# VectorE's small jobs at other periods of an attention step

## The diff under test

Normalise stands right behind take_output in period 0. The low parts of weights (values, keys, experts) stand one period later on VectorE; ScalarE makes their high parts at the periods of before. The constant Y_IN goes from 3 to 2, so project_o on TensorE, its addition on VectorE and the wait for it come one period earlier (in the last step at 3 in place of 4).

```diff
-OT_IN, Y_IN, SPLIT_V_IN, SPLIT_K_IN, Q_IN = 1, 3, 3, 4, 5
+OT_IN, Y_IN, SPLIT_V_IN, SPLIT_K_IN, Q_IN = 1, 2, 3, 4, 5
...
-                    if q == OT_IN and n > 0:
-                        normalise(n - 1)
...
-                    if q == SPLIT_V_IN and n + 1 < STEPS:
+                    if q == SPLIT_V_IN + 1 and n + 1 < STEPS:
                         split_v(n + 1)
-                    if q == SPLIT_K_IN and n + 2 < STEPS:
+                    if q == SPLIT_K_IN + 1 and n + 2 < STEPS:
                         split_k(n + 2)
-                    if q in EXPERTS_IN and 0 < n < 5:
-                        split_experts(2 * (n - 1) + EXPERTS_IN.index(q))
+                    if q - 1 in EXPERTS_IN and 0 < n < 5:
+                        split_experts(2 * (n - 1) + EXPERTS_IN.index(q - 1))
                     if q == 0 and n > 0:
                         take_output(n - 1)
+                        normalise(n - 1)
```

## The program it belongs to

```python
# cross attention: 16 heads of 64, the bulk of the work
q, k, v = heads(layernorm(x) @ w_q), heads(ctx @ w_k), heads(ctx @ w_v)
x = x + merge(softmax(q @ k.T * 64 ** -0.5) @ v) @ w_o
# attention of 16 heads of 16 by hyperbolic distance: softmax(-arccosh(...)) @ v
x = x + merge(softmax(-dist(q2, k2)) @ v2) @ wo.T
# 8 experts, one for each row: gelu(x @ W1[e] + b1[e]) @ W2[e] + b2[e]
x = x + expert_ffn(layernorm(x))
```

## Where the time went without the edit

| what | value |
| --- | --- |
| time, median of 3 runs | 549.79 us |
| profiled execution: its own time, its span | 556.06 us, 554.2 us |
| spans of the eight cores | 543.6 to 554.2 us |
| granted TensorE clock of the cores | 0.970 to 0.997 of full speed |
| TensorE busy | 511.9 us, 92% |
| VectorE busy | 325.4 us, 59% |
| ScalarE busy | 374.9 us, 68% |
| GpSimd busy | 309.4 us, 56% |
| one reduction for the maxima, VectorE | 1.22 us, 128 of them |
| one low part of an experts' quarter, VectorE | 1.34 us, 8 of them |
| one low part of keys' or values' weights, VectorE | 0.99 and 1.09 us, 8 of each |
| reciprocal of normalise, VectorE | 0.17 us, 7 of them |

### Its profile

How to read it: one execution, slowest core, us unless ns; L and a number is a source line. 1 busy time by engine, 2 the same in 40 slices (tenths; PEclk the granted TensorE clock), 3 DMA queues, 4 the chain that set the end, 5 groups by cost and what they waited for, 6 DMA issues and landing times.

```text
span 554.2 us, 17587 instructions; the slowest of 8 cores (543.6 to 554.2 us)
## 1 busy us (share of the span) xinstructions
PE 511.9 (92%) x7643; PEld 377.7 (68%) x7643; DVE 325.4 (59%) x427; ACT 374.9 (68%) x497; POOL 309.4 (56%) x266
## 2 busy tenths in 40 slices
PE   2988999999999999999999999999999999989997
PEld 1336777667666776667666766777777688868866
DVE  4885655567565656676556666565556544456332
ACT  3856767777777677767767776767777778734930
POOL 0706666666756666666666576666666677730000
PEclk9989999999999999999999999999999999997857
DMA  8683000000000010001000000000000000000000
GB/s 225 229 267 115 2 31 3 1 12 7 25 2 1 12 31 2 2 12 30 2 2 11 12 4 1 2 11 3 3 2 12 2 4 2 2 1 2 1 0 7
DMA packets 6126, 15.21 MB, mean 27 GB/s; under 512 B 914, under 2 KB 3490, under 8 KB 5794
## 3 DMA queue, kind: packets, MB, share of 16 engines
q1 hardware_dynamic: 6050, 14.09, 8.2%
HBM read 14.02 MB, written 0.07 MB: 25 GB/s over the span
## 4 chain that ended last, share of the span: by engine, by line
PE 72%; DVE 15%; ACT 8%; issue 3%; DMA 1%; POOL 0%; SPq 0%; ACTq 0%; DVEq 0%
PE ps L424 13%; PE ps L435 12%; PE ps L471 12%; DVE m_part L1036 6%; PE ps L492 5%; PE ps L488 5%; PE ps L446 4%; PE ps L490 4%; PE ps L463 4%; ACT p_raw L842 3%; ACT p_hi L851 3%; PE ps L507 3%; DVE v_sb L1055 2%; PE ps L759 1%; PE ps L526 1%
## 5 line engine op out<-in xcount | busy, mean ns | idle before, releaser
L1285 POOL TENSOR_TENSOR p_lo<-p_raw,p_hi 128x512 f16<-128x512 f32 x247 | 295.2, 1216 | 165.2 <-ACT p_hi L851 163.9
L1036 DVE TENSOR_REDUCE m_part<-ps 128x2 f32<-128x1024 f32 x128 | 155.1, 1220 | 84.3 <-PE ps L446 78.7
L842 ACT ACTIVATE p_raw<-ps 128x1024 f32<-128x1024 f32 x128 | 130.9, 1023 | 42.5 <-PE ps L471 32.8
L851 ACT ACTIVATE p_hi<-ps 128x1024 f16<-128x1024 f32 x128 | 131.4, 1026 | 0.0
L488 PE MATMUL ps<-v_sb,p_hi 128*128 128x65 f16 x1024 | 100.2, 192 | 0.6 <-POOL p_lo L1285 0.5
L490 PE MATMUL ps<-v_sb,p_hi 128*128 128x64 f16 x1024 | 100.2, 192 | 0.0
L492 PE MATMUL ps<-v_sb,p_lo 128*128 128x65 f16 x1024 | 100.0, 194 | 0.0
L490 PEld LDWEIGHTS ps<-v_sb,p_hi 128*128 128x128 f16 x1024 | 93.8, 97 | 5.2
L488 PEld LDWEIGHTS ps<-v_sb,p_hi 128*128 128x128 f16 x1024 | 93.9, 98 | 4.9 <-POOL p_lo L1285 0.6
L492 PEld LDWEIGHTS ps<-v_sb,p_lo 128*128 128x128 f16 x1024 | 93.8, 97 | 0.0
L435 PE MATMUL ps<-wv_hi,ctx_hi 128*128 128x128 f16 x512 | 89.4, 220 | 1.4 <-DVE k_lo L1029 1.4
(11 more groups left out here) (170 smaller groups left out, 764.0 us busy)
## 6 DMA issues: line engine op xcount, KB each, us to landing
stage<-in_ctx SPq DMA_DIRECT2D x8, 512.0 KB, 10.8
stage<-in_w SPq DMA_DIRECT2D x2, 2048.0 KB, 13.8
wqk_raw<-in_wqk SPq DMA_DIRECT2D x8, 256.0 KB, 5.4
wv_raw<-in_wv SPq DMA_DIRECT2D x8, 128.0 KB, 4.2
wo_raw<-in_wo SPq DMA_DIRECT2D x8, 128.0 KB, 2.2
aqk_T<-in_aqk SPq DMA_DIRECT2D x1, 512.0 KB, 13.9
avo_T<-in_avo SPq DMA_DIRECT2D x1, 512.0 KB, 15.4
x_sb<-in_x SPq DMA_DIRECT2D x1, 256.0 KB, 3.4
```

The costliest lines, as they stand in the source:

```text
L842: copy(p_raw[:, s:s + 2, :, :].rearrange("p k h q -> p h k q"), ps[:, first:first + 2, :].rearrange("p h (k q) -> p h k q", k=2), ACT.Exp, ...
L851: copy(p_hi[:, s:s + 2, :, :].rearrange("p k h q -> p h k q"), ps[:, first:first + 2, :].rearrange("p h (k q) -> p h k q", k=2), ACT.Exp, ...
L1036: nc.vector.tensor_reduce(m_part[:, j, t, :], ps[:, bank:bank + 2, :], AX.X, ALU.max) \
L1285: nc.gpsimd.tensor_tensor(p_lo[:, s % NP, :, :].rearrange("p h q -> p (h q)"), p_raw[:, s % NX, :, :].rearrange("p h q -> p (h q)"), p_hi[ ...
```

## Measured

Faster: a run takes 3.8% less time than it did.

The changed kernel takes 529.58 us (median of 4 runs, 529.14 to 529.97). The kernel before took 550.18 us beside it (549.68 to 550.93). The ratio is 0.9624, with a 95% interval of 0.9608 to 0.9641: 20.6 us less.

The account below looks back on a forecast made before the run. TensorE was taken to bound the attention steps, held up by VectorE. Gains of 6 + 9.6 + 3 = 18.6 us at most, less 3 us, gave 15.5 us and a forecast of 534.5 us, between 530.5 and 541.

Parts of the forecast that it names:

- the deduction: 3 us taken off the summed gain of 18.6 us, for normalisation's tight fit, ScalarE's lateness and the tail.
- normalisation's tight fit: VectorE, period 0: multiply of about 1.02 us and reciprocal of 0.17 us just fit the 1.37 us idle gap.
- ScalarE's lateness: ScalarE's order is unchanged, its expert copies still ahead of v_sb with little room; shares the 3 us taken off.
- the tail: End of the kernel, said not to change; shares the 3 us taken off.
- Normalisation: Moved from between period 1's last maxima and the transposes to period 0: 1.0 us in each of six steps, 6 us.
- The experts: VectorE's eight low parts of experts, one period later, no longer wait for ScalarE's high part: 1.2 us each, 9.6 us.
- The low parts of the weights: Keys' low parts on VectorE in six steps: the rest of 12.9 us behind m_part and v_sb, about 3 us.
- The sum of the waits: TensorE's waits for o_norm 7.0 us, the maxima's results 9.8 us, v_sb 3.1 us: 19.9 us, the most to win.
- The strongest way to the other side: TensorE with fewer pauses is granted a lower clock, taking back the gain and more, 553 us; slower had chance 0.03.

## Looking back

### Why the prediction was wrong

**The main cause of the outcome.** VectorE's small jobs held up TensorE, and moving them took 20.3 us out of the seven attention steps that hold them, 18.3 us of it pauses of TensorE. The attention runs in eight steps, 0 to 7, each of eight periods; steps 0 to 6 last 52 to 60 us each. Normalise was worth 7.5 us, the experts' low parts about 9.7 us, and the low parts of keys' and values' weights 3.2 us. With normalise alone moved the steps gained 7.5 us (the kernel took 548.08 us against 554.68 us beside it), with all low parts alone moved 12.9 us (541.0 us against the same), and the two add up to the whole within 0.1 us. The kernel with the whole change went from 550.18 to 529.58 us.

**The direction and the mechanism were right.** The prediction said that TensorE's waits for VectorE, 19.9 us in all by the trace of before, bound the change; that normalise stood between the last maxima of period 1 and the transposes; and that VectorE stood behind a high part which ScalarE made only at the end of the period, and so came late to the maxima. The last was put to the test without touching VectorE's order: with only ScalarE's high parts of the experts made one period earlier, the kernel took 543.61 us against 554.68 us, and each step with experts fell from 59.70 to 57.29 us, the same 2.4 us that separated steps with and without experts before.

**The step that failed was the deduction.** The prediction summed 6 + 9.6 + 3 = 18.6 us, called that the most, took 3 us off "for normalisation's tight fit, ScalarE's lateness and the tail", and forecast 15.5 us, 534.5 us (549.79 - 15.5 would be 534.3), with a range that began at 530.5 us. The kernel took 529.58 us, below that. Without the deduction the forecast would have been 531.2 us; the other 1.7 us up to the steps' 20.3 us are the terms below. None of the three reasons for the deduction cost anything:

- Normalisation's fit isn't tight. The prediction set 1.02 + 0.17 us against a gap of 1.37 us. In its new place the multiplication takes 0.42 to 0.43 us in six of seven steps, at a moment when GpSimd is idle, and VectorE idles another 0.70 us before the next maxima.
- ScalarE isn't late in a way that matters. Even with the output's projection back in period 3, which leaves ScalarE the least room beside the experts' copy, its copy of v_sb ended 0.5 us before VectorE used it, and the steps kept their 55.61 us (that kernel took 535.34 us against 554.95 us beside it).
- The tail was no part of the 18.6 us, which was a sum over steps 0 to 6. Nothing was to be taken off for it.

**Three terms of the sum were too small, one of them clearly.** Normalisation was counted at 1.0 us a step, because the transposes would still wait for the maxima. It gave 1.25 us, as measured with normalise alone moved: after the change the transposes start as soon as the keys' projection has ended, with no wait, as the chain of waits of the changed kernel (start us, us, what) shows at 269.00 + 1.43 = 270.43 us:

```profile
269.00 1.43 PE ps L424 x6
270.43 0.33 PE ps L519 x2
```

That is 1.5 us more in six steps. The experts gave 9.7 us for the 9.6 us of the sum. The low parts of the weights gave 3.2 us for about 3 us, and not where they were looked for: the prediction named the keys' alone, about 0.5 us in each of six steps. Steps 1 to 5 gave 0.44 us each and step 0 gave 1.0 us. There the low part of values' weights cost as well. It stands in the chain of waits of the kernel before (core 3) in step 0, beside that of keys' weights:

```profile
63.40 1.18 DVE wv_lo L1009
...
70.63 1.18 DVE wk_lo L1009
```

In step 1 of the same chain only the one for keys' weights is left. Moving the low parts of keys and values alone shortened step 0 by 0.9 to 1.0 us. In steps 1 to 6 the low part of values fell into the period of the output's projection, whose 0.86 to 1.02 us of TensorE work gave VectorE time to catch up; step 0 has no such projection. Behind the low part of values VectorE went on to the maxima without a pause in step 0, and still idled 0.20 us in step 5:

```profile
64.50 1.21 DVE L1036 TENSOR_REDUCE m_part<-ps 128x2 f32<-128x1024 f32 x1
...
360.59 1.23 DVE L1036 TENSOR_REDUCE m_part<-ps 128x2 f32<-128x1024 f32 x1 [0.20 <-PE ps L446]
```

Step 6, which has only the low part of values, gained nothing from moved low parts (56.59 us in both), which fits; no run took the projection away to prove it.

**The sum of the waits was taken as the most that could be won, and that was nearly right.** The prediction said 19.9 us at most, and the steps gained 20.3 us. In the list of waits 19.9 - 0.7 - 0.9 = 18.3 us went. In the windows of steps 0 to 6 on core 3 TensorE's idle time fell by the same 18.3 us, from 23.3 to 5.0 us, and its busy time by 2.0 us, from 382.7 to 380.7 us. So the rest lies in time that the profile counts as busy; why it fell was not followed further.

**The strongest way to the other side didn't come.** A lower clock for a TensorE with fewer pauses would have shown in the steps. The granted clock in steps 1 to 6 is 1.00 on core 3 before and after. In step 0 it is 0.97 on some cores of both kernels (54.89 us on core 1 before, 53.86 us on core 1 after, for 53.26 and 52.25 us at full clock), on five cores before and three after. Behind the steps it falls in both kernels: to 0.77 to 0.97 on the cores before, to 0.88 to 0.97 after.

### What to carry to other kernels

A job that another engine feeds belongs, on an engine that works in order, behind the point where its input is surely there and not right behind its producer; moving the producer forward did the same here. What it costs in the wrong place is not its duration but how late it makes the urgent job behind it. Such costs can be read from one trace: compare the same stretch with and without the job (59.70 and 57.29 us here), and sum the waits of the bounding engine by releaser. Once the gap and the durations have been read, take off only what a row shows, and add what each wait hides behind it; and where many small jobs move, compare step lengths and not whole times, as the length of one of steps 1 to 6 here repeats to 0.05 us and the whole time only to some us.

### What the runs showed of the hardware

The same multiplication of VectorE, 128x256 float32 from two operands in SBUF, took 1.07 us where it began while GpSimd worked and 0.43 us where GpSimd stood idle for most of it. In the kernel before, GpSimd's timeline shows, for the multiplication that VectorE began at 344.22 us and ended 1.08 us later:

```profile
343.86 2.45 POOL L1285 TENSOR_TENSOR p_lo<-p_raw,p_hi 128x512 f16<-128x512 f32 x2 [1.42 <-ACT p_hi L851]
```

and in the kernel after, for one that ran from 265.96 to 266.39 us:

```profile
263.38 2.27 POOL L1284 TENSOR_TENSOR p_lo<-p_raw,p_hi 128x512 f16<-128x512 f32 x2 [1.50 <-ACT p_hi L851]
266.33 2.27 POOL L1284 TENSOR_TENSOR p_lo<-p_raw,p_hi 128x512 f16<-128x512 f32 x2 [0.68 <-ACT p_hi L851]
```

It fell almost wholly between 265.65 and 266.33 us, when GpSimd was idle. GpSimd's pair is longer too, 2.45 us in place of 2.27 us. The low parts of keys' weights likewise went from a mean of 0.99 to 0.42 us, while those of the experts, which now begin while GpSimd is in the middle of a pair, went from 1.34 to 1.67 us. The Trainium skill, "SBUF — State Buffer", section "Who interferes with whom", states that a VectorE instruction with two inputs in SBUF contends with a GpSimd instruction that reads SBUF. These rows agree: 1.07 against 0.43 us on VectorE, 2.45 against 2.27 us on GpSimd. No run took GpSimd's work away, so the cause is read from traces only.

The granted clock in the stretch behind the steps, and in step 0, differs from core to core and from execution to execution of one kernel: 56.81 us at 0.97 and 64.82 us at 0.77 for the same work before. With the time being that of the slowest core, this can move whole times by some 6 to 8 us: that is the spread of the tails, and the kernel before took from 549.68 to 556.14 us in all of its executions but one. What made it fall on one core and not on another was not found.
